# Another order for the head of a two-layer graph kernel: loads, W1lo and the gamma and beta products

**Profiler page.** One profiled execution on the slowest core, in us unless ns is written; L12 is line 12 of the kernel. 1 busy time (PEld: TensorE's weight loads), 2 busy tenths in 40 slices (PEclk: granted clock), 3 DMA queues, 4 the chain that ended last, 5 costly groups with the idle time before them and its releaser, 6 DMA issues.

```text
span 437.2 us, 9780 instructions
## 1 busy us (share of the span) xinstructions
PE 423.7 (97%) x3228; PEld 402.6 (92%) x3228; DVE 386.7 (88%) x1085; ACT 339.4 (78%) x838; POOL 354.7 (81%) x524
## 2 busy tenths in 40 slices
PE   6899999999999999999999999999999999999993
PEld 6789999999999999999999999999999999999983
DVE  1869889998999899999999999999999998999995
ACT  5686876869788788778778877877887887877754
POOL 2478767898888889888888988888898888796874
PEclk9999999999999999999999999999999999999998
DMA  7734121223222233311223332122332222110012
GB/s 227 195 75 97 27 54 42 62 62 102 49 56 76 86 85 85 84 51 46 78 78 84 84 82 53 46 78 78 84 84 62 84 61 63 48 38 19 31 49 72
DMA packets 62190, 31.92 MB, mean 73 GB/s; under 512 B 35792, under 2 KB 61520, under 8 KB 62160
## 3 DMA queue, kind: packets, MB, share of 16 engines
q1 hardware_dynamic: 62160, 31.54, 26.8%
HBM read 19.33 MB, written 8.39 MB: 63 GB/s over the span
## 4 chain that ended last, share of the span: by engine, by line
PE 90%; DVE 4%; DMA 2%; ACT 1%; SPq 1%; issue 1%; POOL 0%; POOLq 0%; DVEq 0%
PE ps L2793 84%; PE ps L2872 3%; PE ps L2880 3%; DMA x<-in_L_gnn_beta_dram 1%; DMA HTb<-Hb 1%; DVE out_t L1798 1%; DVE z L1849 0%; DVE z L1857 0%; DVE a_pre L1792 0%; SPq L220 0%; DVE Glo L1853 0%; PE ps L2848 0%; SPq L190 0%; ACT HT L973 0%; DVE xd L1914 0%
## 5 line engine op out<-in xcount | busy, mean ns | idle before, releaser
L461 POOL TENSOR_TENSOR res<-x,a_pre 128x512 f32<-128x512 f32 x31 | 40.1, 1294 | 12.6 <-ACT a_pre L1063 12.4
L441 POOL TENSOR_TENSOR hwlo<-hw,hwhi 128x512 fp32r<-128x512 f32 x31 | 40.2, 1295 | 7.7 <-ACT hwhi L1040 7.7
L419 POOL TENSOR_TENSOR xlo<-x_t,xhi 128x512 fp32r<-128x512 f32 x32 | 41.7, 1303 | 1.2 <-ACT xhi L999 1.2
L457 POOL TENSOR_TENSOR xdlo<-xd,xdhi 128x512 fp32r<-128x512 f32 x31 | 40.3, 1300 | 1.9 <-ACT xdhi L1055 1.9
L433 POOL TENSOR_TENSOR xb<-x_t,b_b 128x512 f32<-128x512 f32 x32 | 41.6, 1299 | 0.0
L2793 PE MATMUL ps<-Ghi,vlo 128*128 128x256 f32 x256 | 40.8, 282 | 0.0
L2793 PE MATMUL ps<-Glo,vhi 128*128 128x256 f32 x256 | 40.8, 282 | 0.0
L2793 PE MATMUL ps<-Ghi,vhi 128*128 128x256 f32 x256 | 40.6, 281 | 0.0
L2793 PE MATMUL ps<-W1hi,uhi 128*128 128x512 f32 x128 | 40.4, 397 | 0.0
L2793 PE MATMUL ps<-W1lo,uhi 128*128 128x512 f32 x128 | 40.3, 396 | 0.0
L2793 PE MATMUL ps<-W1hi,ulo 128*128 128x512 f32 x128 | 40.2, 396 | 0.0
(11 more groups left out here) (173 smaller groups left out, 1560.5 us busy)
## 6 DMA issues: line engine op xcount, KB each, us to landing
adj_t<-in_adj_dram SPq DMA_DIRECT2D x32, 256.0 KB, 2.9
x_t<-in_x_dram SPq DMA_DIRECT2D x32, 256.0 KB, 3.2
out_dram<-out_t SPq DMA_DIRECT2D x31, 256.0 KB, 3.1
wd_t<-in_adj_dram SPq DMA_DIRECT2D x64, 1.0 KB, 2.7
z<-in_L_gnn_W_dram SPq DMA_DIRECT2D x2, 512.0 KB, 5.5
HTb<-Hb SPq DMA_TRANSPOSE x58, 2.4
b_b<-in_L_gnn_b_dram SPq DMA_DIRECT2D x2, 256.0 KB, 7.5
x<-in_L_gnn_gamma_dram SPq DMA_DIRECT2D x1, 256.0 KB, 5.0
```

The costliest lines, as they stand in the source:

```text
L419: nc.gpsimd.tensor_tensor(xlo[:, j2], x_t[:, j], xhi[:, j2].bitcast(F32), ALU.subtract).then_inc(g_x, 1)
L441: nc.gpsimd.tensor_tensor(hwlo[:, j2], hw[:, j2], hwhi[:, j2].bitcast(F32), ALU.subtract).then_inc(g_w, 1)
L457: nc.gpsimd.tensor_tensor(xdlo[:, j2], xd[:, j2], xdhi[:, j2].bitcast(F32), ALU.subtract).then_inc(g_xd, 1)
L461: nc.gpsimd.tensor_tensor(res[:, j2], x1[:, j], th[:, j2], ALU.add).then_inc(g_res, 1)
```

**Old kernel.**

| what | value |
|---|---|
| time, median of 3 runs | 439.59 us (439.41 to 441.15) |
| time of the profiled execution | 439.03 us |
| its span | 437.2 us |
| TensorE matmuls busy | 423.7 us (97%) |
| VectorE busy | 386.7 us (88%) |
| GpSimd busy | 354.7 us (81%) |
| ScalarE busy | 339.4 us (78%) |
| mean granted TensorE clock | 0.996 |
| matmuls in the chain that ended last | 90% of the span |

**Computes.**

```python
def hypergraph_conv(x, adj, W, b):
    H = (adj != 0).astype(x.dtype)
    w = adj.reshape(N, -1)[:, :C]                # first row of adj
    xw = jnp.einsum('ncd,hd->nch', x, W)
    Dn = jnp.einsum('nce,ne->nc', H, w)
    Dn = jnp.where(Dn > 0, 1.0 / Dn, 0.0)
    Be = H.sum(axis=1)
    Be = jnp.where(Be > 0, 1.0 / Be, 0.0)
    m = Be[:, :, None] * jnp.einsum('nce,nch->neh', H, xw)
    return Dn[:, :, None] * jnp.einsum('nce,neh->nch', H, m) + b

# layer 0
h = jax.nn.relu(hypergraph_conv(x, adj, W1, b1))           # W1: 512 x 256
h = layer_norm(h, gamma, beta)
y = hypergraph_conv(h, adj, W2, b2) + x                    # W2: 256 x 512
x = _layernorm(x + y)
# layer 1
norm = dinv[:, None] * max(adj != 0, eye) * dinv[None, :]
x = _layernorm(x + jnp.tanh(norm @ (x @ W) + b))
```

**Patch.** The loads, the order of work on every engine in the head, and a few steps of the tail are put in another order. W1 and x(0) are loaded ahead of the second adj; the transposes of W1, W1hi and W1lo come ahead of S(0)'s low part; the gamma and beta products, two instructions in each of two functions before, are four functions that stand behind Slo(0), the last of them later still. The transposes of H(1) move from ahead of S(0) to behind U(0). Up to the loop, other steps of graphs 0 to 8 change places on all engines. In the tail, the low part of one half of the last hw and one half of the last residual add go from GpSimd to VectorE. The loop is as it was. Function definitions that only change places are left out here.

```diff
@@ sync: loads
             load_adj(0, 0)
             wd_row(0, 0)
             wd_diagonal(0, 0)
+            load_w1()
+            load_w2()
+            load_x(0, 0)
+            load_gamma_beta()
             load_adj(1, 1)
-            load_w2()
-            load_gamma_beta()
-            load_x(0, 0)
-            load_w1()
-            load_x(1, 1)
-            load_w_and_biases()
             wd_row(1, 1)
             wd_diagonal(1, 1)
+            load_w_and_biases()
+            load_x(1, 1)
             wd_row(2, 2)
             wd_diagonal(2, 2)
             load_adj(2, 2)
+            load_x(2, 2)
...
@@ scalar: head
             act.wait_ge(s_adj[0], 16)
             signs(0, 0)
-            act.wait_ge(s_adj[1], 16)
-            signs(1, 1)
             act.wait_ge(p_ht0, 1)
             ht_copy_from_psum(0, 0)
...
             hb_high(0, 0)
-            ht_copy_from_psum(1, 1)
+            act.wait_ge(w1_ps, 1)
+            w1_high()
             act.wait_ge(s_x[0], 16)
             x_high(0, 0)
             act.wait_ge(p_s, 1)
             s_high(0, 0)
+            act.wait_ge(s_adj[1], 16)
+            signs(1, 1)
+            act.wait_ge(p_u, 1)
+            u_high(0, 0)
+            act.wait_ge(p_ht1, 1)
+            ht_copy_from_psum(1, 1)
...
@@ vector: head
             invert_cnt(0, 0)
+            dve.wait_ge(w1_hi, 1)
+            w1_low()
+            dve.wait_ge(a_s, 1)
+            read_scalars(0, 0)
+            s_low(0, 0)
             dve.wait_ge(s_w2, 16)
             dve.wait_ge(s_gb, 32)
-            gamma_product()
-            beta_product()
-            dve.wait_ge(a_s, 1)
-            read_scalars(0, 0)
-            dve.wait_ge(gb_n, 1)
+            gamma_product0()
+            gamma_product1()
+            beta_product0()
+            dve.wait_ge(gb_n, 2)
             g_mean_make()
-            dve.wait_ge(v_sc, 1)
             invert_d(0, 0)
+            dve.wait_ge(gm_ready, 1)
+            centre_g()
+            dve.wait_ge(a_u, 1)
+            u_low(0, 0)
...
             invert_cnt(1, 1)
-            s_low(0, 0)
+            beta_product1()
             dve.wait_ge(s_id, 7)
+            dve.wait_ge(bb_n, 2)
             spread_b_sum()
-            add_self(0, 0)
...
@@ tensor: head
             pe.wait_ge(s_id, 7)
-            keep_busy(3, 34)
-            pe.wait_ge(a_h, 2)
-            transpose_h1()
+            keep_busy(3, 29)
+            pe.wait_ge(a_h, 1)
             transpose_h0()
-            keep_busy(3, 29)
-            pe.wait_ge(a_hb, 1)
-            pe.wait_ge(g_wl, 1)
-            s_product(0, 0)
-            keep_busy(1, 14)
-            pe.wait_ge(a_ht, 2)
+            keep_busy(3, 20)
+            pe.wait_ge(a_ht, 1)
             pe.wait_ge(s_w1, 16)
             transpose_w1()
+            pe.wait_ge(a_hb, 1)
+            pe.wait_ge(g_hb, 1)
+            s_product(0, 0)
+            keep_busy(1, 31)
             pe.wait_ge(v_s, 1)
             pe.wait_ge(g_x, 1)
             u_product(0, 0)
+            pe.wait_ge(a_h, 2)
+            transpose_h1()
+            keep_busy(0, 9)
             pe.wait_ge(g_c, 1)
             transpose_g()
-            pe.wait_ge(w1_lo, 1)
+            pe.wait_ge(v_u, 1)
+            r_product1(0, 0)
+            pe.wait_ge(b_c, 1)
             bw_product()
-            pe.wait_ge(v_u, 1)
-            r_product0(0, 0)
-            r_product1(0, 0)
             pe.wait_ge(a_hb, 2)
-            pe.wait_ge(g_wl, 2)
+            pe.wait_ge(g_hb, 2)
             s_product(1, 1)
-            pe.wait_ge(v_z1, 1)
-            transpose_z0(0, 0)
-            transpose_z1(0, 0)
+            r_product0(0, 0)
             pe.wait_ge(v_s, 2)
             pe.wait_ge(g_x, 2)
             u_product(1, 1)
+            pe.wait_ge(v_z0, 1)
+            transpose_z1(0, 0)
+            transpose_z0(0, 0)
+            keep_busy(6, 6)
...
             r_product1(2, 2)
-            pe.wait_ge(v_dn, 3)
+            pe.wait_ge(g_xd, 1)
+            z_product(0, 0)
             s_product(3, 3)
...
@@ gpsimd and vector: tail
-            pool.wait_ge(a_w, 33)
-            last_hw_low1()
-            pool.wait_ge(a_th, 32)
-            last_residual_add0()
+            dve.wait_ge(a_w, 33)
+            last_hw_low1()
+            dve.wait_ge(a_th, 32)
+            last_residual_add0()
```

More of the change, by code:

```diff
@@ L149, in bass_resnorm_graph_layers @@
             sem(n) for n in ("y_summed", "y_bn", "y_stats", "xd_ready", "z_lo"))
[L150 to L153, removed]
+        v_a, v_bno, v_ago, d_hwl_last, d_xdl_last = (
+            sem(n) for n in ("agg_biased", "o_bn", "o_stats", "last_hw_low", "last_xd_low"))
+        d_res_last, d_o_last = (
+            sem(n) for n in ("last_residual_add", "last_normalise"))
         g_bl, g_wh, g_wl, g_hb, g_dinv = (
@@ L426, in make_dinv, with halve_b2 @@
                 nc.gpsimd.tensor_tensor(dinv[:, j], sc_in[:, j2, 2:4], half_pow[:], ALU.pow).then_inc(g_dinv, 1)
+            def halve_b2():
+                nc.gpsimd.tensor_tensor(b2h_b[:], b2_b[:], halves[:].unsqueeze(2).to_broadcast([P, CT, D]), ALU.mult).then_inc(b2_half, 1)
             def weights_low():
@@ L523, in _ @@
             w_high(0, 0)
+            pool.wait_ge(g_wh, 1)
+            w_low(0, 0)
             pool.wait_ge(a_bh, 1)
@@ L553, in _ @@
             x_bias(0, 0)
+            w_low(2, 2)
             pool.wait_ge(v_sc, 2)
             make_dinv(1, 1)
+            pool.wait_ge(s_wd[3], 32)
+            w_high(3, 3)
             pool.wait_ge(v_agv, 1)
@@ L578, in _ @@
             y_rstd_dinv(0, 0)
+            w_low(3, 3)
+            pool.wait_ge(v_agv, 2)
+            v_rstd(1, 1)
+            pool.wait_ge(a_xd, 1)
+            xd_low(0, 0)
+            x_bias(2, 2)
             pool.wait_ge(a_nmy, 1)
@@ L660, in _ @@
             make_dinv(5, 1)
+            pool.wait_ge(v_ago, 2)
+            o_rstd(1, 1)
             x_bias(5, 1)
@@ L666, in _ @@
             v_rstd(5, 1)
+            pool.wait_ge(a_nmo, 2)
+            o_shift_make(1, 1)
             w_low(7, 3)
@@ L669, in _ @@
             be_low(7, 3)
+            pool.wait_ge(a_th, 3)
+            residual_add(2, 2)
             pool.wait_ge(g_bl, 8)
@@ L1170, in _ @@
             s_high(0, 0)
+            act.wait_ge(s_adj[1], 16)
[4 more added lines that the diff above has]
+            ht_copy_from_psum(1, 1)
             act.wait_ge(a_ht, 2)
             guard_cnt(1, 1)
[L1173 to L1176, removed]
+            act.wait_ge(v_bi, 2)
+            be_high(1, 1)
+            act.wait_ge(a_bh, 2)
+            hb_high(1, 1)
+            act.wait_ge(g_ps, 1)
+            g_high()
             act.wait_ge(s_x[1], 16)
             x_high(1, 1)
[L1179 to L1187, removed]
+            act.wait_ge(p_s, 2)
+            s_high(1, 1)
             act.wait_ge(s_adj[2], 16)
             signs(2, 2)
[L1190 to L1191 removed]
+            act.wait_ge(v_z1, 1)
+            relu1(0, 0)
+            weights_high()
+            act.wait_ge(p_u, 2)
+            u_high(1, 1)
+            act.wait_ge(p_v1, 1)
+            v_high1(0, 0)
             act.wait_ge(p_v0, 1)
             v_high0(0, 0)
[L1194 to L1200 removed]
+            relu0(0, 0)
             act.wait_ge(p_ht2, 1)
             ht_copy_from_psum(2, 2)
[L1203 to L1204 removed]
             act.wait_ge(a_ht, 3)
             guard_cnt(2, 2)
+            act.wait_ge(v_z1, 2)
+            relu1(1, 1)
+            act.wait_ge(v_bi, 3)
+            be_high(2, 2)
             act.wait_ge(s_x[2], 16)
             x_high(2, 2)
[L1209 to L1214 removed]
             bw_copy()
@@ L1229, in _ @@
             v_high1(1, 1)
+            act.wait_ge(s_adj[0], 32)
+            signs(4, 0)
+            act.wait_ge(s_ht[1], 32)
+            ht_copy(3, 3)
+            act.wait_ge(a_ht, 4)
+            guard_cnt(3, 3)
+            act.wait_ge(v_bi, 4)
+            be_high(3, 3)
+            act.wait_ge(p_u, 3)
+            u_high(2, 2)
             act.wait_ge(a_bh, 4)
             hb_high(3, 3)
-            relu0(1, 1)
-            act.wait_ge(p_u, 3)
-            u_high(2, 2)
-            act.wait_ge(v_agy, 1)
-            y_negate_mean(0, 0)
+            act.wait_ge(v_xd, 1)
+            xd_high(0, 0)
             act.wait_ge(s_x[3], 16)
             x_high(3, 3)
+            y_negate_mean(0, 0)
+            act.wait_ge(v_z0, 3)
+            relu0(2, 2)
             act.wait_ge(v_w, 2)
             hw_high(1, 1)
+            act.wait_ge(p_z, 1)
+            z_high(0, 0)
             act.wait_ge(g_nby, 1)
-            act.wait_ge(v_xd, 1)
             make_x1(0, 0)
-            xd_high(0, 0)
             act.wait_ge(p_s, 4)
             s_high(3, 3)
-            act.wait_ge(v_z0, 3)
-            relu0(2, 2)
-            act.wait_ge(s_x[0], 32)
-            x_high(4, 0)
             act.wait_ge(v_z1, 3)
@@ L1254, in _ @@
             v_high0(2, 2)
+            act.wait_ge(s_x[0], 32)
+            x_high(4, 0)
+            act.wait_ge(p_v1, 3)
```

(177 more changed lines are left out.)

376 lines of the change are left out of this document (136 added, 240 removed).

**Forecast.** TensorE was taken as the bound, so only head and tail could save: 2.9 - 1.6 = 1.3 us in the head plus 0.2 us in the tail, 439.6 - 1.5 = 438.1 us, expected between 436.7 and 440.0 us.

**After the run.** About level: a run takes 0.17% less time than it did.

The changed kernel takes 438.76 us (median of 14 runs, 438.33 to 439.38) against 439.53 us for the kernel before, run beside it: 0.77 us less, a ratio of 0.9983 with a 95% interval of 0.9976 to 0.9991. The forecast was 438.1 us. The profiled execution has a span of 436.6 us, 0.6 us under that of before; the one profiled for the kernel before, at 439.03 us, is the fastest of its 14 runs.

A forecast was written before the change was run, and what follows sets the result against it.

The forecast's parts named there:

- TensorE bounds the kernel behind the head: Whole kernel: TensorE busy 339.83 of 340 us between 80 and 420 us; only savings in first or last stretch count.
- U(0) earlier by 2.9 us, at 11.6 to 11.8 us: Head: U(0) moves from 14.59 us, with 1.8 us from Slo's order and 1.0 us for S(0) not awaiting second adj.
- Slo ahead of the products: Head, VectorE: Slo put before the four gamma and beta products, worth 13.87 - 12.05 = 1.8 us.
- 1.0 us idle ahead of G's transposes, 0.4 us for the transposes of H(1): Head, given back: G's transposes wait on VectorE, 1.0 us idle; H(1)'s transposes, earlier hidden in the wait, cost 0.4 us.
- Net 1.3 us by the time the first two graphs are through: End of first two graphs: 2.9 - 1.6 = 1.3 us, including 0.2 us for new waits around U(1) and fillers.
- Behind that TensorE is full in either order: After the first two graphs: TensorE full in both orders, loop unchanged, so the 1.3 us net stays.
- The strongest way to the other side: Second adj and x(1) landing last, or z_product(0) ahead of S(3), stall TensorE by 3 us: 441 us; slower overall 0.08.
- The tail gives 0.2 us, out of TensorE's idle time between 420 and 430 us: Last stretch: two halves moved from GpSimd to VectorE may take 0.2 us of 0.9 us idle.
- The savings were taken off the median time of the kernel before: Final sum for the whole kernel: 439.6 - 1.5 = 438.1 us.

**Why the prediction was right in its range and direction, and 0.66 us too low.**

The kernel became 0.77 us faster, 438.76 us, where 1.5 us and 438.1 us were forecast. The main cause of the gain and of its size: the new order of the head puts TensorE 1.5 us ahead by Y(0) at 31 us, and 1.1 us of that are given back between 40 and 44 us, 0.7 of them because x(3) now lands late. With x(3)'s load alone issued ahead of the wait that holds it back, the changed kernel took 438.06 us instead of 438.76, and its lead in the loop was 1.12 us instead of 0.43. The same edit in the kernel before won nothing (ratio 1.0004, 0.9994 to 1.0015). That 438.06 us is close to the forecast is partly luck, as the last point below shows.

- **TensorE bounds the kernel behind the head.** Right for the loop: between 80 and 420 us it is busy for 339.75 of 340 us after the change, and a lead of 0.43 us at 98 us is still 0.41 at the end of that stretch.
- **U(0) earlier by 2.9 us, at 11.6 to 11.8 us.** Right, by two terms that were each a little off: S(0) starts 1.31 us earlier (8.91 instead of 10.22 us) where 1.0 was put down, and the stretch from S(0) to U(0) is 1.61 us shorter where Slo ahead of the products was to bring 1.8. U(0) starts at 11.67 instead of 14.59 us. Its conditions held only together. In the kernel before with little more than Slo(0) moved ahead of the gamma and beta products, U(0) came 0.9 us earlier and the kernel took 441.44 us, 2.0 us more, as G's transposes waited 2.13 us. In the changed kernel with the first loads in the old order, W1 held TensorE up for 4.55 us and the kernel took 445.30 us.
- **1.0 us idle ahead of G's transposes, 0.4 us for the transposes of H(1).** Right to 0.2 us: from the fillers' start at 13.42 us to G's transposes at 14.49 it is 1.07 us, and the transposes of H(1) take 0.23 us from their start to the next instruction.
- **Net 1.3 us by the time the first two graphs are through.** Nearly right: 1.52 us at Y(0). On the way the product for hw's bias lost about 0.5 us to a slow VectorE instruction (below).
- **"Behind that TensorE is full in either order."** This is the step that failed. In the changed kernel TensorE is not full between 40 and 50 us: 9.35 of 10 us busy, against 10.00 before, with 0.25 us lost ahead of Z(0) and 0.8 us ahead of A(0). The forecast took the fullness of the loop for that of all graphs behind the second, without following the new order of ScalarE and of the DMA queue there. ScalarE makes the signs of graph 3 at 28.91 instead of 23.94 us. The DMA queue waits for them before it may issue anything more, so x(3) is issued at 37.96 us instead of 33.85, ScalarE idles 2.02 us for it, and zhi(0) and A(0) are late.
- **The strongest way to the other side** named late loads and Z(0) ahead of S(3), with 3 us. The kind was right; the load was x(3) and not x(1) or the second adj, and the size about 1.1 us.
- **The tail gives 0.2 us, out of TensorE's idle time between 420 and 430 us.** Near in size, 0.15 us, but not from there: TensorE is busy for 9.10 of these 10 us after the change and 9.11 before. It is made of two terms of opposite sign. The lead shrinks from 0.41 us at 418 us to 0.28 at the last Y, which waits for the last hwlo, now both halves on VectorE; that loss of 0.13 us was read from the two traces and not tested alone. The residual adds, one behind the other on VectorE, win 0.28 us: with one half put back on GpSimd the time was 439.04 us and the stretch from the last A product to the last normalise 5.39 us instead of 5.11.
- **The savings were taken off the median time of the kernel before.** The rows they were read from belong to its fastest execution. In the two traces the account closes: 0.43 us of lead in the loop, less 0.13, plus 0.28, make 0.58 us, and the spans differ by 0.6. The times differ by 0.77 us because two more amounts come in, of opposite sign. The traced execution of the kernel before has a span of 437.2 us, but the median of 14 others is 437.7, so the typical gain in the span is some 0.5 us larger; in an execution with a span of 437.8 us, that of the kernel before with x(3) issued early, beta landed 0.49 us later and U(0) and the loop came 0.5 us later with it, so the head is likely where executions differ. And outside the span the changed kernel takes 2.12 us on average (14 runs) and the kernel before 1.80 (14 runs beside the experiments), a loss of 0.3 us that no step of the forecast has. It is there also with the first loads in the old order (2.14 us) and with half of the residual add back on GpSimd (2.10); what it is, no trace shows, and its cause stays open.

That A(0) and Z(0) merely stand too early in TensorE's order was the strongest rival. With A(0) put behind Y(1) the kernel took 440.55 us: Y(1) then waited 0.93 us for x1(0), which is just as late, and W(2) another 0.86 us for VectorE. So that order alone does not explain the loss. The 0.25 us ahead of Z(0) remain with x(3) early and belong to the chain through xd; no run took them away.

**What to carry to other kernels.**

When the head of a full pipeline is reordered, follow the lead from stage to stage at named products (U(0), Y(0), W(2), the loop) instead of summing savings at its start; here 2.92 us became 1.68, 1.52 and 0.43. A load that needs nothing should not stand in a queue behind a wait for another engine's result: once that result moves, the load moves with it, and the stall appears elsewhere ten to fifteen microseconds later. Where TensorE is let idle in a head, price what comes next at the low clock too, since a wait of 4.55 us cost 6.5. A trace is one execution: place it among the others before its rows are taken off a median.

**What the runs showed of the hardware.**

VectorE and GpSimd hold each other up. The last residual add of 128x256 took 0.42 us on VectorE alone and 0.74 us beside the add of the other half on GpSimd, which itself took 0.72 us. It ended 431.23 + 0.74 - (430.97 + 0.72) = 0.28 us behind GpSimd's. The same shape of wait is seen in the head of the kernel after, where spreading b's sum takes 1.34 us beside GpSimd's HBlo (0.47 us in the kernel before) and again ends 0.28 us behind it:

```profile
15.94 1.34 DVE L1828 TENSOR_SCALAR res<-ones_sq,b_sum 128x128 f32<-128x128 f32 x2
15.96 1.04 POOL L412 TENSOR_TENSOR HBlo<-HT,Belo 128x512 fp32r<-128x512 f32 x1
```

TensorE needs that sum for the product for hw's bias, which starts at 17.33 us, 0.98 us behind the start of the last matmuls of R(0) ahead of it, where 0.46 is the usual step; so it lost some 0.5 us. What this wait is worth in time was only argued from these rows, no run took it away. In the kernel before, the last of the four gamma and beta products took 1.75 us beside GpSimd's xlo, against 0.69 for each of the other three, and xlo took 1.72 us instead of 1.28: that is 1.1 us of the time for which Slo(0), and so U(0), had to wait there. The Trainium skill (SBUF — State Buffer, "Who interferes with whom") says that a VectorE instruction with two SBUF inputs contends with a GpSimd instruction that reads SBUF, that one in a mode with two ports contends with GpSimd too, and that whoever issues first holds the shared ports for the whole instruction. By that rule the last adds run one after the other on either pair of engines; the traces agree: VectorE's add ends 0.28 us behind GpSimd's, and side by side they gain nothing.

The granted clock followed TensorE's idle time. After a wait of 2.13 us it was 0.74 on average between 15 and 20 us, and after one of 4.55 us 0.57 between 10 and 15 us, with eight float32 transposes at 1.97 and 1.94 us against 1.09 and 1.04; in the changed kernel, whose longest wait in the head after TensorE's first matmuls was 0.95 us, it stayed at 1.00, as it did in the kernel before with waits of 1.76 and 1.33 us. The Trainium skill (TensorE: Matmul & The Clock Gate, "What's actually happening") says that the throttled clock is the default and activity releases it; the two runs agree.
